# Turning the softmax probabilities of two units at once in a local-attention pipeline

## The edit

PE no longer turns the probabilities in each slot: in the odd slot it makes the four transposes of both units of the pair, into all 512 columns of the bank PS_PT, and signals once. ACT no longer copies in the odd slot: at the start of the next even slot it copies the 512 columns of both units. The counts of the semaphores pT_ready and pT_kept are now by pair. The number of transposes, all other instructions and their order are as before.

```diff
@@ POOL, normed_probs
-                    after(pool, pT_ready, G - 3)
+                    after(pool, pT_ready, (G - 4) // DUO + 1)
@@ ACT, turned_probs
-                    act.wait_ge(pT_ready, K - KEEP_P + 1)
+                    act.wait_ge(pT_ready, (K - KEEP_P) // DUO + 1)
                     after(act, o_ready, duos(it, u, s, KEEP_P) - 1)
-                    act.copy(probs_T[:, (s - KEEP_P) % 4, :, :],
-                             ps[:, PS_PT, 0:2 * P].rearrange("p (j q) -> p j q", j=2)).then_inc(pT_kept, 1)
+                    act.copy(probs_T[:, s:s + DUO, :, :],
+                             ps[:, PS_PT, :].rearrange("p (a j q) -> p a j q", a=DUO, j=2)).then_inc(pT_kept, 1)
@@ ACT, odd_slot
-                turned_probs(it, nominal, u, s, K)
                 if (u, s) == (0, 3):
                     gelu(it, nominal, u, s)
@@ PE, weighted_values
-                    pe.wait_ge(pT_kept, K - VALUES + 2)
+                    pe.wait_ge(pT_kept, (K - VALUES) // DUO + 1)
@@ PE, turn_probs
-                    after(pe, pT_kept, G)
-                    for j in range(2):
-                        last = nc.tensor.transpose(ps[:, PS_PT, P * j:P * (j + 1)],
-                                                   probs[:, (s - TURN_P) % SLOTS, 2 * j:2 * j + 2, :]
-                                                   .rearrange("p j k -> p (j k)"), ident)
+                    after(pe, pT_kept, G // DUO)
+                    for side in range(DUO):
+                        for j in range(2):
+                            at = 2 * P * side + P * j
+                            last = nc.tensor.transpose(ps[:, PS_PT, at:at + P],
+                                                       probs[:, (s - TURN_P - 1 + side) % SLOTS, 2 * j:2 * j + 2, :]
+                                                       .rearrange("p j k -> p (j k)"), ident)
                     last.then_inc(pT_ready, 1)
@@ PE, even_slot
                 feed_forward(it, nominal, u, s)
-                turn_probs(it, nominal, u, s, K)
                 turn_chunk(it, nominal, u, s, K)
```

## What the kernel has to compute

```python
def attn_layer(x, Wqkv, qs, ksc, Wo):
    q, k, v = split(x @ Wqkv)                  # 16 heads of 64
    q, k = l2norm(q) * qs, l2norm(k) * ksc     # then rotary embedding with xpos scales
    ...
    sim = einsum('bhwie,bhwje->bhwij', bq, bk2) * 8.0      # 32 queries x 64 keys a window
    sim = where(mask, -finfo.max, sim)
    attn = softmax(sim, -1)
    out = einsum('bhwij,bhwje->bhwie', attn, bv2)
    return out.reshape(b, n, INNER) @ Wo

for i in range(6):
    x = attn_layer(shift_tokens(x), ...) + x
    x = ffn_layer(shift_tokens(x), ...) + x
```

## The kernel as it stood

| what | value |
|---|---|
| median of 3 runs | 1857.65 us (1855.99 to 1859.38) |
| the profiled execution, its own time | 1858.77 us |
| its span | 1857.0 us |
| PE busy | 1609.6 us (87%) |
| DVE (VectorE) busy | 1502.3 us (81%) |
| ACT busy | 1431.6 us (77%) |
| POOL busy | 933.0 us (50%) |
| chain that ended last | PE 47%, ACT 28%, DVE 14%, issue 10% |
| L700, ACT's copy of the turned probabilities | 384 times, 156.9 us busy, 409 ns mean |
| L1255, PE's transposes of the probabilities | 768 times |

### Profiler output for the unedited kernel

The page is one execution under the profiler, slowest core; times in us unless marked ns, Lnnn a source line. Parts: engine busy times, 40 slices in busy tenths (PEclk is TensorE's granted clock), DMA queues, the critical chain, the costliest instruction groups (busy, mean ns, idle before and its releaser), DMA issues.

```text
span 1857.0 us, 79494 instructions
## 1 busy us (share of the span) xinstructions
PE 1609.6 (87%) x30084; PEld 1124.7 (61%) x30084; DVE 1502.3 (81%) x3369; ACT 1431.6 (77%) x5312; POOL 933.0 (50%) x1837
## 2 busy tenths in 40 slices
PE   2489899899898898998998998998988989989976
PEld 2366666666566566666666666665666666666653
DVE  6698987988888778879879888888788798798763
ACT  3377978878878778779788788787787797797871
POOL 1176555456455455455554564554564554545530
PEclk9699999999999999999999999999999999999998
DMA  3022222222222222212222221222222222222210
GB/s 105 23 58 58 59 58 55 53 64 64 60 54 63 55 51 68 72 48 61 59 51 65 71 60 49 52 63 64 62 61 58 49 51 62 61 49 51 52 45 24
DMA packets 203419, 106.27 MB, mean 57 GB/s; under 512 B 33830, under 2 KB 200100, under 8 KB 203044
## 3 DMA queue, kind: packets, MB, share of 16 engines
q1 hardware_dynamic: 203044, 101.19, 21.7%
HBM read 18.38 MB, written 1.05 MB: 10 GB/s over the span
## 4 chain that ended last, share of the span: by engine, by line
PE 47%; ACT 28%; DVE 14%; issue 10%; SPq 1%; DMA 0%; ACTq 0%; DVEq 0%; POOL 0%
ACT exps L735 12%; PE ps L1312 11%; PE ps L1327 9%; PE ps L1190 6%; PE ps L1221 4%; PE ps L1350 4%; ACT attn_T L774 3%; PE ps L1373 3%; PE ps L1268 3%; PE ps L1181 3%; DVE neg_max L930 2%; ACT v_tokens L749 2%; PE ps L1255 2%; ACT gate_sb L708 2%; DVE rotated L991 2%
## 5 line engine op out<-in xcount | busy, mean ns | idle before, releaser
L735 ACT ACTIVATE exps<-ps,neg_max 128x64 f32<-128x64 f32 x1536 | 466.7, 329 | 168.2 <-DVE neg_max L930 167.7
L573 POOL TENSOR_TENSOR rotated<-rotated,twice_inv_norm 128x512 f32<-128x512 f32 x384 | 400.2, 1043 | 28.6 <-POOL twice_inv_norm L549 1.3
L537 POOL TENSOR_TENSOR correction<-seed 128x16 f32<-128x16 f32 x192 | 41.3, 215 | 622.6 <-ACT seed L764 622.6
L735 ACT ACTIVATION_READ_ACCUMULATOR exps<-ps,neg_max 128x1 f32 x1536 | 339.0, 221 | 0.0
L558 POOL TENSOR_TENSOR probs<-exps,inv_sum 128x256 f32<-128x256 f32 x384 | 236.0, 614 | 136.7 <-DVE inv_sum L936 135.2
L953 DVE TENSOR_TENSOR sin_part<-ps,rot 128x256 f32<-128x256 f32 x768 | 287.3, 416 | 15.6 <-ACT squares L783 15.6
L1312 PE MATMUL ps<-wqkv_high,shifted_low 128*128 128x512 f32 x576 | 269.8, 468 | 11.2 <-DVE rotated L991 6.5
L962 DVE TENSOR_REDUCE norm<-squares 128x8 f32<-128x512 f32 x384 | 260.6, 679 | 15.5 <-ACT squares L783 14.6
L982 DVE TENSOR_TENSOR ps<-ps,rot 128x512 f32<-128x512 f32 x384 | 266.8, 695 | 3.0 <-issue 0.7
L1221 PE MATMUL ps<-q_buf,v_moved 64*64 64x32 f32 x9216 | 216.6, 220 | 59.4 <-ACT exps L735 39.9
L991 DVE TENSOR_TENSOR rotated<-ps,sin_part 128x512 f32<-128x512 f32 x384 | 261.5, 681 | 3.6
(11 more groups left out here) (162 smaller groups left out, 3084.8 us busy)
## 6 DMA issues: line engine op xcount, KB each, us to landing
v_moved<-v_tokens SPq DMA_DIRECT2D x768, 64.0 KB
v_moved<-v_tokens SPq DMA_DIRECT2D x764, 32.0 KB, 2.4
wqkv_raw<-in_L_ffn_Wqkv_dram SPq DMA_DIRECT2D x48, 192.0 KB, 2.7
wo_sb<-in_L_ffn_Wo_dram SPq DMA_DIRECT2D x6, 512.0 KB, 5.5
shifted<-stream SPq DMA_DIRECT2D x24, 128.0 KB
shifted<-stream SPq DMA_DIRECT2D x24, 127.8 KB
w_sb<-in_L_ffn_W_dram SPq DMA_DIRECT2D x6, 341.0 KB
out_dram<-x_tok SPq DMA_DIRECT2D x4, 256.0 KB, 2.5
```

What stands on the lines that cost most here:

```text
L573: pool.tensor_tensor(rotated[:, cs, :].rearrange("p (h d) -> p h d", h=8), rotated[:, cs, :].rearrange("p (h d) -> p h d", h=8), twice_inv ...
L735: last = act.activation(exps[:, s % 2, j, :], ps[:, scores_bank(s), j * KT:(j + 1) * KT], ACT.Exp, bias=neg_max[:, s % 2, j:j + 1], accum_ ...
```

## On the chip

Change in run time: -0.95%.

The changed kernel takes 1840.06 us (median of 4 runs, 1837.90 to 1840.38). Beside it the kernel before took 1856.90 us on the same chip. The ratio is 0.9905 (95% interval 0.9888 to 0.9922): faster by 17 us, a little under 1%.

The account below looks back on a forecast made before the run. No single engine was taken as the bound: TensorE and ScalarE take turns. Three pairs x 0.25 us x 24 turns gave 18 us at most, cut to about 14: 1857.65 - 14 = 1843.5 us, between 1833 and 1856.

Parts of the forecast that it names:

- The copy is moved, not saved: ScalarE's copies: a pair of slots pays 0.48 instead of 0.50 us; 0.25 us leaves the odd slot, 0.23 us enters the even.
- The even slot hides the longer copy: ScalarE's even slot: the longer copy should be hidden where ScalarE idles before its exponents, 174 times, 0.96 us each.
- the opposite outcome: Even slot: unhidden 0.23 us delays exponents in half of 192 pairs, 22 us against 14, about 1865 us; slower: chance 0.09.
- How many places gain: ScalarE's odd slots on the chain: three of eight pairs a turn, 0.25 us each, 24 turns, 18 us at most.
- TensorE's transposes only move: TensorE's transposes go from the even to the odd slot; their sum stays, and nothing is counted for them.
- The discount for slots paced otherwise: Next slots paced by VectorE or a longer TensorE row lose some gain: 18 us becomes about 14 us.

## Looking back

### Why the prediction was right

**The cause.** The change made the kernel 17 us faster (1840.06 against 1856.90 us, ratio 0.9905, interval 0.9888 to 0.9922) because it took a 0.25 us copy out of ScalarE's odd slots, where ScalarE runs back to back up to the copy of the attention outputs that TensorE's next even slot waits for, and put it into the even slots, where ScalarE mostly waits for the maximum of the scores. Three runs show it. With ScalarE's part of the change alone, TensorE turning the probabilities in every slot as before, the kernel took 1835.28 us (1858.65 us before on that chip). With an idle 256-column copy, whose result nothing uses, put into the odd slots of the changed kernel it took 1860.82 us. With the same idle copy in the even slots it took 1840.89 us. The total of ScalarE's work hardly moved: ahead of the same next instruction a 256-column copy holds it for 252 ns and a 512-column one for 465 ns, 39 ns less for a pair.

**The copy is moved, not saved: right.** The prediction counted 0.50 us against 0.48 us for a pair of slots and gave nothing for the difference; by the medians the pair saves 0.04 to 0.05 us. If ScalarE's sum had been the limit, the idle copy would have cost the same in either slot. It cost 20 us in one and nothing measurable in the other, with ScalarE busy for 1474.2 and 1477.1 us.

Here the Trainium skill, Perfetto Trace Analysis, section "Optimizing Scalar/DVE Operations", says that grouping operations into larger ones can improve throughput if the engine is saturated. ScalarE was busy for 77% of the span before and after, and the 39 to 49 ns that grouping saved on each of 192 pairs would be 7.5 to 9.4 us if all of them counted; the trace and the runs put the gain on the place of the copy. The page gives about 51 ns of fixed cost for a ScalarE operation on PSUM; the traces have 39 to 49 ns for the one operation less, near it, and the measurement decides.

**The even slot hides the longer copy: right but for one pair.** This was also the step on which the opposite outcome hung (about 1865 us, if the copy delayed the exponents for which TensorE's odd slot waits). The wait of the exponents for the maximum was 167.7 us before. With the idle copy added in the even slot that wait fell from 154.1 to 109.2 us, and the time stayed. In the eighth pair of a turn the longer copy was not hidden: with ScalarE's part alone TensorE's weighted values started 4.43 us after the scores instead of 4.23 us. That cost nothing, because the exponents of the odd slot waited for their maximum from VectorE either way, until 6.06 and 6.10 us after the scores. The prediction did not see this.

**How many places gain: too few were counted.** The prediction took three of eight slot pairs of a turn from a stretch of the chain, 0.25 us each, 18 us in all. With ScalarE's part alone four pairs gained, the second, third, fourth and seventh of a turn, by 0.26, 0.16, 0.27 and 0.27 us. That is 0.96 us of a turn of 71.98 us, or 23 us in 24 turns; the measured times give 23 us on one chip (1858.65 less 1835.28 us) and 20 us on another (1856.92 less 1837.06 us). The prediction's three are the second, fourth and seventh; the third is the one it missed. The trace of the kernel before had more to count from: in six of the eight pairs TensorE started the next scores 0.15 or 0.16 us after the outputs' copy ended, thus ScalarE set that boundary. Two of the six gave nothing. In both, the exponents of the odd slot waited for VectorE and not for the copy ahead of them: in the fifth pair they started 0.08 us after their maximum, 6.45 us after the scores, with and without the change, and in the eighth 0.03 us after it.

**TensorE's transposes only move: wrong as a step.** The prediction counted nothing for them since their sum stays. But their place matters in the same way as that of ScalarE's copy. In the first pair of a turn TensorE's even slot ends in a wait for the exponents, so that taking 0.22 us out of it gave nothing (4.82 us before and after), while the odd slot grew from 3.38 to 3.60 us. In the sixth pair the even slot is bound by TensorE and gained 0.21 us. These two nearly cancel; most of the loss is in the seventh pair, which took 8.76 us with the whole change and 8.62 us with ScalarE's part alone, because there TensorE's own longer odd slot set the end: the next scores started 0.26 us after the outputs' copy instead of 0.14 us. Over a turn the move costs 0.17 to 0.20 us in four traces, 4 to 5 us a launch. In run times it is less certain: 1839.86 us with the whole change against 1837.06 us with TensorE's transposes put back, side by side, with intervals that overlap.

**The sum.** The terms by the traces are -23 us for ScalarE's copy and 4 to 5 us back for the transposes. Together they are about the 18 us that the prediction counted at first, by luck: its count of places was too low by about as much as its count of nothing for the transposes. The discount for slots paced otherwise (18 us cut to 14 us, for 1843.5 us forecast) was not needed for ScalarE's copy: with ScalarE's part alone the three counted pairs gained 0.26 or 0.27 us each, the whole copy. With the discount the forecast is 3.4 us above the measured time, well inside its range of 1833 to 1856 us.

**The page before, read with this result.** TensorE was the busiest engine (87%) and none of its work was removed. The Trainium skill, Perfetto Trace Analysis, section "Optimization Strategies", says that when the matmul engine is idle waiting for others, one should optimize those that block the critical path. This trace agrees: TensorE's wait for the outputs' copy was 69.9 us before and 42.3 us after.

### What to carry to other kernels

In a pipeline that alternates between two kinds of slots, an engine can be a limit in one kind and idle in the other, and its busy share over the whole span does not show it; moving an instruction from the kind where it runs back to back ahead of a result that others wait for, to the kind where it waits, is worth at most about its full start-to-start cost in each such slot (here 0.16 to 0.27 us in four pairs, for a copy of 0.25 us). Look for those slots at each boundary, over a whole period and not over the few that one stretch of the chain shows: which engine releases it within a tenth or two of a microsecond? Then look whether that engine waits for something else between the instruction and the boundary, as it did in two of the six pairs here. Judge every piece of work that moves along with it in the same way: a move of 0.22 us of matmuls out of a slot that ends in a wait gives nothing back and costs where it lands.

### What the runs showed of the hardware

A 256-column copy on ScalarE from SBUF to SBUF held it for 0.30 us, a copy of as many columns from PSUM for 0.25 us; the two also wait for different semaphores, so the difference is not put down to the memory alone. Doubling the columns of the PSUM copy took 465 ns instead of 252 ns ahead of the same next instruction (477 instead of 263 ns ahead of another), so most of the cost is in the columns: merging two such copies saved only 39 to 49 ns.
